# A state-space mixer and experts on one core: operands moved to PSUM, repeats and sums moved between engines

**Trace summary.** One profiled execution on the slowest core, in us unless ns is written; L12 is line 12 of the kernel. 1 busy time (PEld: TensorE's weight loads), 2 busy tenths in 40 slices (PEclk: granted clock), 3 DMA queues, 4 the chain that ended last, 5 costly groups with the idle time before them and its releaser, 6 DMA issues.

```text
span 616.7 us, 6153 instructions
## 1 busy us (share of the span) xinstructions
PE 453.2 (73%) x1612; PEld 183.2 (30%) x1612; DVE 533.7 (87%) x545; ACT 420.9 (68%) x678; POOL 498.5 (81%) x148
## 2 busy tenths in 40 slices
PE   5837787876866775959696868686978696868596
PEld 3413232332413231313132323232333232213142
DVE  3349999999999999999789979997999899979643
ACT  3646877869684787777757777777678777765610
POOL 0039999999999698989778989898889898989800
PEclk9867698879789699798979797979787979769699
DMA  5299392936557346565655484747564746471001
GB/s 208 72 248 215 87 204 66 193 102 142 134 108 167 79 120 130 124 125 137 164 136 131 112 189 115 153 111 189 122 145 112 189 122 144 120 182 60 26 26 44
DMA packets 36490, 81.02 MB, mean 131 GB/s; under 512 B 5024, under 2 KB 6960, under 8 KB 34152
## 3 DMA queue, kind: packets, MB, share of 16 engines
q1 hardware_dynamic: 36312, 80.28, 54.6%
q10 hardware_dynamic: 144, 0.36, 0.2%
HBM read 68.22 MB, written 12.40 MB: 131 GB/s over the span
## 4 chain that ended last, share of the span: by engine, by line
DVE 21%; issue 12%; DMA 12%; PE 11%; ACT 11%; POOL 7%; SPq 5%; DVEq 0%; ACTq 0%; POOLq 0%
DVE HS L964 13%; DMA WR<-scr_w 10%; POOL PR L1138 6%; DVE DB L946 4%; ACT DA L714 3%; PE WPZ L435 2%; PE YP L519 2%; DVE DU L937 2%; ACT L838 2%; DMA scr_du<-DU 2%; ACT L832 2%; SPq L292 1%; SPq L287 1%; SPq L297 1%; PE BQ L492 1%
## 5 line engine op out<-in xcount | busy, mean ns | idle before, releaser
L1138 POOL TENSOR_TENSOR PR<-HS,CREP 128x2048 f32<-128x2048 f32 x72 | 333.1, 4627 | 46.9 <-DVE HS L964 46.9
L964 DVE TENSOR_TENSOR_SCAN HS<-DA,CARRY,DB 128x512 f32<-128x512 f32 (+1 forms) x256 | 298.0, 1199 | 13.8 <-ACT DA L714 13.8
L714 ACT ACTIVATE DA<-DTREP,AN 128x512 f32<-128x512 f32 x288 | 195.2, 685 | 138.4 <-DVE HS L964 130.6
L1148 POOL TENSOR_TENSOR DB<-DUREP,BS 128x1024 f32<-128x1024 f32 x72 | 170.2, 2364 | 39.3 <-DMA DUREP<-scr_du 34.2
L492 PE MATMUL BQ<-U,WB 128*128 128x512 f32 x144 | 97.8, 767 | 88.0 <-DVE DB L946 82.3
L519 PE MATMUL YP<-PR,PB 128*32 128x512 f32 x576 | 92.9, 696 | 28.0 <-POOL PR L1138 28.0
L946 DVE TENSOR_TENSOR DB<-DUREP,BQ 128x1024 f32<-128x1024 f32 x72 | 86.0, 1194 | 6.9 <-DMA DUREP<-scr_du 6.5
L964 DVE TENSOR_TENSOR_SCAN HS<-DA,HINIT,DB 128x512 f32<-128x512 f32 (+1 forms) x64 | 62.6, 997 | 6.5 <-ACT DA L714 6.5
L492 PEld LDWEIGHTS BQ<-U,WB 128*128 128x128 f32 x144 | 27.2, 222 | 128.7 <-DVE DB L946 119.1
L705 ACT ACTIVATE BS<-BQ 128x512 f32<-128x512 f32 x72 | 41.7, 579 | 1.9 <-PE BQ L492 1.9
L454 PE MATMUL WPU<-XN,WU 128*128 128x256 f32 (+1 forms) x190 | 40.5, 361 | 3.4 <-DVE XN L877 2.7
(11 more groups left out here) (144 smaller groups left out, 484.5 us busy)
## 6 DMA issues: line engine op xcount, KB each, us to landing
DUREP<-scr_du SPq DMA_DIRECT2D x72, 256.0 KB, 4.6
DTREP<-scr_dt SPq DMA_DIRECT2D x72, 256.0 KB, 7.6
CREP<-scr_c SPq DMA_DIRECT2D x72, 256.0 KB, 10.5
scr_dt<-DTS SPq DMA_DIRECT2D x18, 256.0 KB, 2.0
scr_du<-DU SPq DMA_DIRECT2D x18, 256.0 KB, 2.0
GU<-in_gate_up SPq DMA_DIRECT2D x8, 512.0 KB, 12.0
X<-in_x SPq DMA_DIRECT2D x4, 576.0 KB, 6.7
DN<-in_down SPq DMA_DIRECT2D x8, 256.0 KB, 11.4
```

The lines of the kernel that those rows point to most:

```text
L714: nc.scalar.activation(DA[:, n % RING_A, :], DTREP[k % 2][:, r, :], ACT.Exp, scale=AN[:, 4 * q + r:4 * q + r + 1]).then_inc(s_da, 1)
L964: ins = nc.vector.tensor_tensor_scan(H[m % 2][:, r, cols], DA[:, n % RING_A, cols], DB[m % 2][:, r, cols], start[:, at:at + 1], ALU.mult, ...
L1138: nc.gpsimd.tensor_tensor(PR[m % 2][:], H[m % 2][:], CREP[k % 2][:, q, :].unsqueeze(1).to_broadcast([P, NR, T]), ALU.mult).then_inc(s_prod, 1)
L1148: nc.gpsimd.tensor_tensor(DB[m % 2][:, 2:4, :], DUREP[k % 2][:, 2:4, :], BS[m % 2][:].unsqueeze(1).to_broadcast([P, 2, T]), ALU.mult).then ...
```

**Timings so far.**

| | before |
|---|---|
| median of three runs | 622.21 us |
| the profiled execution | 618.52 us |
| its span | 616.7 us |
| VectorE (DVE) busy | 533.7 us, 87% |
| GpSimd (POOL) busy | 498.5 us, 81% |
| TensorE (PE) busy | 453.2 us, 73% |
| ScalarE (ACT) busy | 420.9 us, 68% |
| DMA queue of most bytes | 80.28 MB, 54.6% of 16 engines |

**Task.**

```python
def reference(x, ...):                        # x: (4, 256, 24, 24)
    x = x + conv(_ln_c(x))                    # mixer below, on 4 sequences of 1 + 2304 steps
    t = _to_tokens(x)
    t = t + ffn(_ln_t(t))                     # 8 experts, top 2
    return _from_tokens(t, x)

def mamba_block(seq, ...):                    # d_model 64, d_inner 128, 16 states
    u, z = split(seq @ in_proj_w.T)
    u = silu(causal_conv4(u) + conv_b)
    dt, Bm, Cm = split(u @ x_proj_w.T)
    dt = softplus(dt @ dt_proj_w.T + dt_proj_b)
    # for every step t
    h = exp(dt_t[:, :, None] * A) * h + (dt_t * u_t)[:, :, None] * B_t[:, None, :]
    y = einsum('bdn,bn->bd', h, C_t)
    y = (y + u * D) * silu(z)
    return y @ out_proj_w.T

def ffn(x, ...):                              # only the first 512 tokens are routed
    gate, up = x @ gate_up_proj[e] + bias     # for each of 8 experts, limited at 7
    inter = (up + 1) * gate * sigmoid(1.702 * gate)
    out += topk_weight * (inter @ down_proj[e] + down_bias)
```

**Change tried.** Five things are changed. Softplus leaves dt in the PSUM bank WPD; VectorE multiplies u by it there, and ScalarE then copies it to DTS. The gate's silu SGL goes to the bank WPZ rather than to SBUF, and WR, the routing weights of the next expert, is loaded at the head of a chunk. The residual that an expert's result is added to goes through TensorE (`ID` times X) into the same PSUM sum, and ScalarE copies the sum to X, where VectorE added before. The first chunk's repeats are split into halves, each with a semaphore of its own, and CREP into its first quarter and the rest. From chunk 1 on, the drive of slot 1 is split three rows to VectorE and one to GpSimd. On TensorE `out_step` and the second `loop_down` come later in their slots; on VectorE `du_product` and `weight_gate` come one row earlier.

```diff
--- before.py
+++ after.py
         GR = SQH[:, 0:NTOK]
-        SGL = PA[:, 0:NTOK]
+        TSQ2 = PA[:, 0:NTOK]
+        SGL = WZ_[:, 0, :]
         IN = XN[:, 0, 0:2 * NTOK].rearrange("p (i t) -> p i t", i=2)
...
 
+        def on_vector(m):
+            return 3 if m >= NQ and m % NQ == 1 else 2
+
         def half2(h):
...
                 sp.dma_start(scr_c[k].rearrange("n q t -> q n t"), CROW[:]).then_inc(s_oc, 16)
-                sp.wait_ge(s_dt, k + 1)
-                sp.dma_start(scr_dt[k], DTS[:]).then_inc(s_odt, 16)
                 sp.wait_ge(s_du, k + 1)
                 sp.dma_start(scr_du[k], DU[:]).then_inc(s_odu, 16)
+                sp.wait_ge(s_dts, k + 1)
+                sp.dma_start(scr_dt[k], DTS[:]).then_inc(s_odt, 16)
                 sp.wait_ge(s_odu, 16 * (k + 1))
...
 
+            def spread_first():
+                sp.wait_ge(s_du, 1)
+                sp.dma_start(scr_du[0], DU[:]).then_inc(s_odu, 16)
+                sp.wait_ge(s_dts, 1)
+                sp.dma_start(scr_dt[0], DTS[:]).then_inc(s_odt, 16)
+                sp.wait_ge(s_odu, 16)
+                sp.wait_ge(s_odt, 16)
+                for h in range(2):
+                    for dst, src, done in ((DUREP, scr_du, s_fdu), (DTREP, scr_dt, s_fdt)):
+                        for n in range(4):
+                            sp.dma_start(dst[0][32 * n:32 * n + 32, 2 * h:2 * h + 2, :],
+                                         src[0][64 * h:64 * h + 64].rearrange("(r d) t -> d r t", r=2)).then_inc(done[h], 16)
+                    if h == 0:
+                        sp.wait_ge(s_c, 1)
+                        sp.dma_start(scr_c[0].rearrange("n q t -> q n t"), CROW[:]).then_inc(s_oc, 16)
+                sp.wait_ge(s_oc, 16)
+                for q0, q1, done in ((0, 1, s_fc), (1, NQ, s_rc[0])):
+                    for n in range(4):
+                        sp.dma_start(CREP[0][32 * n:32 * n + 32, q0:q1, :], scr_c[0, n, q0:q1].rearrange("q t -> (q t)")
+                                     .partition_broadcast(32)).then_inc(done, 16)
+
             def store(k):
...
             for k in range(NCH):
+                if k >= K0 + 2 and (k - K0) % 2 == 0:
+                    sp.wait_ge(s_lsw, k - K0)
+                    sp.dma_start(WR[:], scr_w[(k - K0) // 2].partition_broadcast(P)).then_inc(s_wl, 16)
                 if k + 1 < NCH:
...
                     sp.dma_start(GU[e % 2][:], gate_up[e + 2]).then_inc(s_egu[e % 2], 16)
-                    if e + 1 < NLOOP:
-                        sp.wait_ge(s_lsw, 2 * e + 2)
-                        sp.dma_start(WR[:], scr_w[e + 1].partition_broadcast(P)).then_inc(s_wl, 16)
                 if e >= 0 and odd == 1 and e + 2 < NE:
...
                     pe.wait_ge(s_z, K0 + 2 * e + 3)
+                    pe.wait_ge(s_lsw, 2 * e + 3)
                     pe.wait_ge(s_edn[e % 2], 16 * (e // 2 + 1))
...
                 for m in range(2):
-                    mm = nc.tensor.matmul(WZ_[:, 0, :], DN[e % 2][:, m, i, :], IN[:, m, :],
-                                          start=(m == 0 and e > 0), stop=(m == 1))
-                mm.then_inc(s_ld, 1)
+                    nc.tensor.matmul(WZ_[:, 0, :], DN[e % 2][:, m, i, :], IN[:, m, :],
+                                     start=(m == 0 and e > 0), stop=False)
+                nc.tensor.matmul(WZ_[:, 0, 0:full * HW].rearrange("p (h w) -> p h w", w=HW), ID, xv[:, i, 0:full, :],
+                                 start=False, stop=False)
+                nc.tensor.matmul(WZ_[:, 0, full * HW:NTOK], ID, xv[:, i, full, 0:rest],
+                                 start=False, stop=True).then_inc(s_ld, 1)
 
...
             def out_step(k):
+                if k >= K0:
+                    pe.wait_ge(s_lsw, k - K0 + 1)
                 if k == K0 - 1:
...
                     m = NQ * k + s
-                    if s == 1 and k:
-                        out_step(k - 1)
                     if s == 2 and k < 2 * (B - 1):
...
                     b_step(m + 2)
-                    if s == 0 and k >= K0 + 3 and (k - K0) % 2 == 1:
-                        loop_down((k - K0 - 3) // 2, 1)
                     if s == 2:
                         z_step(k)
+                    if s == 1 and k:
+                        out_step(k - 1)
                     if s == 1:
...
                             pe.wait_ge(s_tsq, i + 1)
-                            mm = nc.tensor.matmul(WU_[:, 0, :], AVG[:], (GR, SGL)[i], start=(i == 0), stop=(i == 1))
+                            mm = nc.tensor.matmul(WU_[:, 0, :], AVG[:], (GR, TSQ2)[i], start=(i == 0), stop=(i == 1))
                         mm.then_inc(s_tvar, 1)
...
                         loop_gate(k - K0)
+                    if s == 0 and k >= K0 + 3 and (k - K0) % 2 == 1:
+                        loop_down((k - K0 - 3) // 2, 1)
                     if s == 3 and k >= K0 + 2 and (k - K0) % 2 == 0:
...
                 act.wait_ge(s_wd, k + 1)
+                nc.scalar.activation(WD_[:, 0, :], WD_[:, 0, :], ACT.Softplus, bias=DTB).then_inc(s_dt, 1)
+
+            def copy_dt(k):
+                act.wait_ge(s_du, k + 1)
                 passed(act, s_odt, 16 * k)
-                passed(act, s_du, k)
-                nc.scalar.activation(DTS[:], WD_[:, 0, :], ACT.Softplus, bias=DTB).then_inc(s_dt, 1)
+                nc.scalar.activation(DTS[:], WD_[:, 0, :], ACT.Copy).then_inc(s_dts, 1)
 
...
                 passed(act, s_scan, n - RING_A + 1)
-                act.wait_ge(s_rdt[k % 2], 64 * (k // 2 + 1))
+                if k == 0:
+                    act.wait_ge(s_fdt[r // 2], 64)
+                else:
+                    act.wait_ge(s_rdt[k % 2], 64 * ((k + 1) // 2))
                 nc.scalar.activation(DA[:, n % RING_A, :], DTREP[k % 2][:, r, :], ACT.Exp,
...
                 act.wait_ge(s_lgr, n + 1)
-                if n:
-                    act.wait_ge(s_lsw, n)
+                act.wait_ge(s_z, K0 + n + 1)
                 nc.scalar.activation(SGL, GR, ACT.Silu, scale=-ALPHA, bias=CA7[:]).then_inc(s_lsg, 1)
...
                 nc.scalar.activation(WD_[:, 0, :], WD_[:, 0, :], ACT.Relu, scale=-1.0, bias=C14[:]).then_inc(s_lu2, 1)
+
+            def loop_add(e, i):
+                act.wait_ge(s_ld, 2 * e + i + 1)
+                nc.scalar.activation(xv[:, i, 0:full, :], WZ_[:, 0, 0:full * HW].rearrange("p (h w) -> p h w", w=HW),
+                                     ACT.Copy).then_inc(s_lfx, 1)
+                nc.scalar.activation(xv[:, i, full, 0:rest], WZ_[:, 0, full * HW:NTOK], ACT.Copy).then_inc(s_lfx, 1)
 
...
                             nc.scalar.preload_act_table_set("natural_log_exp_and_others")
+                        if s == 0 and r == 1 and k < NCH - 1:
+                            copy_dt(k + 1)
+                        if k >= K0 + 3 and (k - K0) % 2 == 1:
+                            if s == 0 and r == 1:
+                                loop_add((k - K0 - 3) // 2, 0)
+                            if s == 1 and r == 0:
+                                loop_add((k - K0 - 3) // 2, 1)
                         if s == 3 and r == 3 and k + 2 < NCH:
...
                 passed(dve, s_odu, 16 * k)
-                nc.vector.tensor_tensor(DU[:], U[k % 2][:], DTS[:], ALU.mult).then_inc(s_du, 1)
+                nc.vector.tensor_tensor(DU[:], U[k % 2][:], WD_[:, 0, :], ALU.mult).then_inc(s_du, 1)
 
...
                 dve.wait_ge(s_bs, m + 1)
-                dve.wait_ge(s_rdu[k % 2], 64 * (k // 2 + 1))
+                if k == 0:
+                    dve.wait_ge(s_fdu[0], 64)
+                else:
+                    dve.wait_ge(s_rdu[k % 2], 64 * ((k + 1) // 2))
                 passed(dve, s_scan, NR * (m - 1))
-                nc.vector.tensor_tensor(DB[m % 2][:, 0:2, :], DUREP[k % 2][:, 0:2, :],
-                                        BQ[:, 0, :].unsqueeze(1).to_broadcast([P, 2, T]), ALU.mult).then_inc(s_db, 1)
+                n = on_vector(m)
+                nc.vector.tensor_tensor(DB[m % 2][:, 0:n, :], DUREP[k % 2][:, 0:n, :],
+                                        BQ[:, 0, :].unsqueeze(1).to_broadcast([P, n, T]), ALU.mult).then_inc(s_db, 1)
 
...
                     passed(dve, s_carry, m - 1)
-                if r == 2:
+                if r == on_vector(m):
                     dve.wait_ge(s_dbp, m + 1)
...
                                                ALU.subtract, ALU.mult).then_inc(s_lin, 1)
-
-            def loop_add(e, i):
-                dve.wait_ge(s_ld, 2 * e + i + 1)
-                nc.vector.tensor_tensor(xv[:, i, 0:full, :], xv[:, i, 0:full, :],
-                                        WZ_[:, 0, 0:full * HW].rearrange("p (h w) -> p h w", w=HW),
-                                        ALU.add).then_inc(s_lfx, 1)
-                nc.vector.tensor_tensor(xv[:, i, full, 0:rest], xv[:, i, full, 0:rest], WZ_[:, 0, full * HW:NTOK],
-                                        ALU.add).then_inc(s_lfx, 1)
 
...
                             drive(m + 1)
```

(23 more changed lines are left out.)

**After the run.** Faster: a run takes 4.0% less time than it did.

The kernel after takes 594.18 us, median of four runs (592.79 to 596.84), against 620.85 us before, run beside it: a ratio of 0.9596, 95% interval 0.9543 to 0.9649, so 26.7 us less by the medians and 4.0% less by the ratio. The forecast was 592 us.

What follows compares the result with a forecast made beforehand. VectorE and GpSimd were taken to bound mid-program time together, with waits costing most in late chunks. About 26 us there, 2 early and 4 at the opening, less 2 for new waits, gave about 30: 622 to 592 us, between 582 and 603.

Steps and rivals of the forecast that it cites:

- late chunks: Mid-program chunks with the experts woven in: some 28.5 us instead of 31.0, for ten or eleven, about 26 us.
- WR's wait: VectorE's wait for the routing weights ahead of SGW: loading them a chunk ahead should remove it, 11.2 us.
- The products: VectorE's DU and SGW, one operand moved to PSUM: 0.86 us for each of 18, 0.70 for each of 12.
- new waits of ScalarE: Deduction from the summed gain for waits that the change adds on ScalarE: 2 us.
- The experts' sums: Adding the experts' results leaves VectorE: 6.7 us of work and 3.5 us of waiting saved.
- The split drive: Third quarter of one drive in four goes to VectorE: half of 1194 ns, 17 times, 10.1 us back.
- GpSimd's relief: The same split drive takes half of 2364 ns off GpSimd, 17 times: 20.1 us.
- The early chunks: Chunks before the experts are woven in: each gains about 0.86 less 0.60 us, GpSimd being nearly full; 2 us counted.
- The opening: Start of the kernel: halved first repeats shorten its 6.5 us wait and the decays' wait, together about 4 us.
- Slower by new waits: ScalarE's waits and bank WPZ's serial use stall scans 3 us per late chunk: about 628 us; slower 0.03.

**Why the prediction was right in its total, and where its terms were not.**

The forecast was 592 us, a gain of 30; measured were 594.18 us, a gain of 26.7. The side, the size and the place (late chunks from 31.0 to about 28.5 us, 26 us in all; measured 30.75 to 28.77, 21.8 us in eleven of them) came out. Its terms did not all.

**The main cause.** Two parts together make most of the gain: the next expert's routing weights WR are loaded at the head of the chunk, and VectorE's two products DU (dt times u) and SGW (an expert's gate times WR) read one operand from PSUM. With both of these undone in the changed kernel, and all else kept, it takes 616.72 us, a ratio of 0.9891 to before, where the full change has 0.9596: of the gain of 4.0%, 1.1% is left. With WR alone loaded late again the kernel took 603.68 us, 9.5 more; with WR alone loaded early the kernel before went from 618.34 to 611.07 us. With the operands alone put back in SBUF it took 602.06 us, 7.9 more. Which of the two is the larger these times do not show, as their intervals overlap; in the late chunks of the traces WR costs 8.0 us and the operands 1.8.

**WR's wait, priced at 11.2 us: right in kind, and worth 7 to 10 alone.** The forecast let VectorE's wait for WR, ahead of SGW, go at its full length. The transfer took 12.1 us behind a chunk's repeats and 512 KB of weights, and 3.1 us at the head of its chunk's loads. A wait was not worth its full length, since the other engines used it: when it went from the kernel before, SGW grew from 1375 to 1970 ns, because GpSimd was no longer idle beside it. What a wait costs also hangs on the rest: put back into the changed kernel, 17.8 us of it cost 9.5 us, and with both operands of the products in SBUF as well, 18.3 us of it cost 14.7 (602.06 to 616.72).

**The products, priced at 15.5 + 8.4 = 23.9 us: the mechanism was right, the size too large.** In the timelines of GpSimd and VectorE in the kernel before, a DU begun at 100.53 us, while GpSimd's drive ran until 102.63, lasted until 103.18, and GpSimd's next product, 4.53 us at the median, then took 5.01:

```profile
100.24 2.39 POOL L1148 TENSOR_TENSOR DB<-DUREP,BS 128x1024 f32<-128x1024 f32 x1
102.56 5.01 POOL L1138 TENSOR_TENSOR PR<-HS,CREP 128x2048 f32<-128x2048 f32 x1
```

```profile
100.53 2.65 DVE L937 TENSOR_TENSOR DU<-U,DTS 128x512 f32<-128x512 f32 x1
```

So most of this DU was waiting, which the profile counts as busy. With one operand in PSUM all 18 took 0.66 to 0.69 us. Nor is PSUM in itself the faster source: in the kernel before, the five SGW that waited for WR, with both operands in SBUF, ran while GpSimd stood idle, and each took 0.69 us, as this one:

```profile
304.23 0.69 DVE L1019 TENSOR_TENSOR SGW<-PA,WR 128x512 f32<-128x512 f32 x1 [2.42 <-DMA WR<-scr_w]
```

The Trainium skill, SBUF — State Buffer, section Who interferes with whom, says that a VectorE instruction with two SBUF inputs contends with a GpSimd instruction that reads SBUF, and that one with at most one SBUF input, outside VectorE's two-port modes, does not. These rows agree, 2.65 against at most 0.69 us. What failed is the step that counted most of what VectorE saves in the late chunks as time: the forecast took off most in the early chunks, for a full GpSimd, and only 2 us for new waits of ScalarE, and counted some 26 us in the late chunks. Undoing the products in the changed kernel gave VectorE 27.2 us more of busy time and cost 7.9, a third of the price: its waits for ScalarE's decays fell from 25.2 to 11.3 us. With WR loaded late as well, undoing them cost 13.0 (603.68 to 616.72). Behind SGW a scan needs a decay that ScalarE makes only after two table loads and three activations; at the SGW looked at, 1.38 us of the 1.62 saved became waiting for it.

**The experts' sums, priced at 6.7 + 3.5 = 10.2 us: mis-sized.** With the sums on VectorE again the kernel took 597.01 us, 2.8 more; in the late intervals, where nearly all of this part acts, its trace is 5.3 us longer. ScalarE, on which VectorE now waits, had taken part of the work over: with the sums back on VectorE its scans and SGW wait 26.7 us for ScalarE, in the changed kernel 31.8.

**The split drive, booked as 10.1 us lost on VectorE: the right sign.** With every drive two to two the kernel took 588.65 us, 5.5 less by the medians and 9.6 by the ratios, so between half of that size and nearly all of it. Not booked by the forecast's sum, but named, was GpSimd's relief of 20.1 us; it is worth nothing here, since with the split GpSimd's waiting for scans doubles from 26.8 to 53.8 us. With the products short, a late chunk is not bound by GpSimd, and this part of the change is a loss.

**The early chunks, priced at 0.3 us each.** In two traces of kernels whose early chunks are the same program as in the changed one (WR late alone, and the sums on VectorE alone) they took 27.96 us on average, 0.3 less than the 28.29 before. In the trace of the changed kernel itself they took 29.00. There TensorE's mean granted clock was lower, 0.80 of 2.4 GHz against 0.94 (a pair of BQ matmuls took 2.08 us at a granted clock of 0.50, the lower level of 1.2 GHz, after TensorE had stood idle for 3.02 us, and 1.02 us later on at 1.00), and ScalarE waited 4.1 us for a variance sum. Windows of the same 28 us, first of the changed kernel, then of the one with only WR put back late; the last figures are the granted clock, the DMA share and GB/s:

```profile
98.00:126.00 28.00, 20.65 (x85) 9.72 (x82) 24.69 (x23) 20.53 (x36) 24.34 (x8) 0.80 0.63 142
```

```profile
98.00:126.00 28.00, 19.72 (x92) 8.68 (x90) 27.27 (x26) 23.16 (x39) 26.57 (x9) 0.94 0.62 142
```

So two traces bear the term out, but single traces differ by 4 us here, for reasons that no run isolated.

**The opening, priced at 4 us.** The first gate came at 70.13 us instead of 74.91; in five other kernels with the first chunk's repeats in halves it came at 69.62 to 72.28. That is 2.6 to 5.3 us, around the 4 expected; no run undid the halves alone.

**Slower by new waits, the way to 628 us,** did not come: scans waited 25.2 us for decays instead of 20.3, and SGW 6.6 us for ScalarE, 11.5 us more in all where 3 in each late chunk was feared.

**The total.** The terms on VectorE and the opening summed to 39 us, of which the forecast kept 30. That discount made the total come out; since single terms missed by up to three quarters, this is in part luck. Undone one by one, WR, products and sums cost 9.5, 7.9 and 2.8 us and the split gives 5.5; with 4 us for the opening that is 18.7 us and not 26.7. The parts are not independent: WR and products together cost 22.5 us by the medians, 5.1 more than one by one, and 18.3 by the ratios, 2.0 more. Some 3 us of the whole gain by the medians, and about 10 by the ratios, are not assigned. No run undid the new order of steps on TensorE and VectorE, apart from the second down projection, and the medians themselves rest on runs that spread over 2 to 9 us.

**What to carry to other kernels.**

An engine's busy time can hold waiting for another engine, as 2.0 us of DU's 2.65 here: compare the same operation's shortest and longest instances before calling an engine full, and try one operand of VectorE's product in PSUM where GpSimd works beside it. Price a removed wait or a shortened step by what stands behind it on the other engines, not by its own length; here between a quarter and four fifths of it was time. When two engines were balanced before a change, a part that rebalances them has to be measured again after the other parts, for it may by then load the engine that has become the slower one.

**What the runs showed of the hardware.**

Two SBUF operands of VectorE beside GpSimd are costly, and both sides pay: GpSimd's drive, begun first, held DU for 2.0 us of its 2.65, and DU then held GpSimd's next product for 0.5 us. One load of 256 KB took 3.1 us at the head of a chunk's loads and 10 to 13 us behind them.
